# Attention with a fused feed-forward block: GpSimd adds four probability blocks instead of three, TensorE sums with one ones-product per head instead of two

**Profiler page.** One profiled execution on the slowest core, in us unless ns is written; L12 is line 12 of the kernel. 1 busy time (PEld: TensorE's weight loads), 2 busy tenths in 40 slices (PEclk: granted clock), 3 DMA queues, 4 the chain that ended last, 5 costly groups with the idle time before them and its releaser, 6 DMA issues.

```text
span 1076.1 us, 12708 instructions
## 1 busy us (share of the span) xinstructions
PE 995.7 (93%) x4512; PEld 717.5 (67%) x4512; DVE 663.8 (62%) x907; ACT 338.6 (31%) x541; POOL 285.1 (26%) x204
## 2 busy tenths in 40 slices
PE   2988999899998999977798999999999999999998
PEld 1754557555664557433486888888888888888886
DVE  6577775777667665677737356644576444854435
ACT  3234441445334432445413112222132222212120
POOL 3434451444544350568300004010040100401000
PEclk9998999989998999889899999999999999999999
DMA  7443243123513233342000011000111002010001
GB/s 234 102 95 79 52 106 79 50 69 80 133 64 78 59 98 100 93 161 79 1 1 0 1 40 40 5 35 1 40 39 39 0 0 58 20 40 1 40 40 78
DMA packets 26524, 62.60 MB, mean 58 GB/s; under 512 B 4496, under 2 KB 4752, under 8 KB 24336
## 3 DMA queue, kind: packets, MB, share of 16 engines
q1 hardware_dynamic: 25968, 61.89, 20.4%
q10 hardware_dynamic: 512, 0.13, 0.1%
HBM read 29.37 MB, written 7.34 MB: 34 GB/s over the span
## 4 chain that ended last, share of the span: by engine, by line
PE 73%; DVE 19%; issue 4%; ACT 2%; DMA 1%; POOL 1%; SPq 0%; DVEq 0%; ACTq 0%; POOLq 0%
PE bank L356 18%; PE bank L358 18%; PE bank L357 18%; PE bank L395 6%; PE bank L542 6%; PE bank L459 4%; DVE neg_max L931 4%; DVE recip L1014 3%; DVE x_in L911 1%; PE bank L499 1%; PE bank L500 1%; DVE pair_min L1132 1%; DVE h L1153 1%; DVE both L1137 1%; DVE xn L911 1%
## 5 line engine op out<-in xcount | busy, mean ns | idle before, releaser
L356 PE MATMUL bank<-xn2T_hi,gu_hi 128*128 128x512 f32 x512 | 199.9, 390 | 3.3 <-ACT silu L838 2.2
L358 PE MATMUL bank<-xn2T_hi,gu_lo 128*128 128x512 f32 x512 | 199.3, 389 | 0.0
L357 PE MATMUL bank<-xn2T_lo,gu_hi 128*128 128x512 f32 x512 | 199.2, 389 | 0.0
L931 DVE TENSOR_REDUCE neg_max<-bank 128x1 f32<-128x512 f32 x256 | 167.4, 686 | 50.3 <-PE bank L395 49.4
L787 ACT ACTIVATE probs<-bank 128x512 f32<-128x512 f32 x256 | 145.4, 596 | 158.2 <-PE bank L459 156.4
L1102 DVE TENSOR_TENSOR h<-bank,silu 128x512 f32<-128x512 f32 x64 | 43.7, 688 | 177.9 <-PE bank L358 177.7
L666 POOL TENSOR_TENSOR p_sum<-probs 128x512 f32<-128x512 f32 x64 | 80.2, 1279 | 237.2 <-ACT probs L787 237.2
L395 PE MATMUL bank<-stack 96*128 96x512 f32 x256 | 119.4, 469 | 13.6 <-DVE neg_max L931 12.3
L459 PE MATMUL bank<-stack 97*128 97x512 f32 x256 | 110.2, 433 | 3.6 <-DVE w_raw_o L939 2.2
L356 PEld LDWEIGHTS bank<-xn2T_hi,gu_hi 128*128 128x128 f32 x512 | 96.1, 188 | 24.5 <-ACT silu L838 2.6
L358 PEld LDWEIGHTS bank<-xn2T_hi,gu_lo 128*128 128x128 f32 x512 | 96.1, 188 | 20.0
(11 more groups left out here) (110 smaller groups left out, 1404.7 us busy)
## 6 DMA issues: line engine op xcount, KB each, us to landing
stack<-qk_parts SPq DMA_DIRECT2D x192, 128.0 KB, 2.4
gu_raw<-w_gu_in SPq DMA_DIRECT2D x16, 512.0 KB, 3.5
y<-x_in SPq DMA_DIRECT2D x4, 1024.0 KB, 4.8
dn_raw<-w_down_in SPq DMA_DIRECT2D x4, 1024.0 KB, 4.7
x_in<-x_in SPq DMA_DIRECT2D x12, 256.0 KB, 3.0
x_dram<-y SPq DMA_DIRECT2D x6, 512.0 KB, 2.8
y<-x_dram SPq DMA_DIRECT2D x3, 1024.0 KB, 5.5
x_out<-y SPq DMA_DIRECT2D x3, 1024.0 KB, 3.9
```

What stands on the lines that cost most here:

```text
L356: nc.tensor.matmul(dst, a_hi, b_hi, start=first, stop=False)
L357: nc.tensor.matmul(dst, a_hi, b_lo, start=False, stop=False)
L358: return nc.tensor.matmul(dst, a_lo, b_hi, start=False, stop=last)
L931: nc.vector.tensor_reduce(neg_max[:, par, u:u + 1], ps_m[u % 2][:], AX.X, ALU.max, negate=True)\
```

**Starting point.**

| what | before |
|---|---|
| time, median of 3 runs | 1076.0 us (1074.43 to 1076.43) |
| span of the profiled execution | 1076.1 us |
| TensorE matmuls busy | 995.7 us, 93% |
| VectorE busy | 663.8 us, 62% |
| ScalarE busy | 338.6 us, 31% |
| GpSimd busy | 285.1 us, 26% |
| GpSimd adds into `p_sum` (L666) | 64 of 1279 ns and 64 of 1320 ns |
| chain that ended last | PE 73%, DVE 19%, issue 4%, ACT 2% |

**Task.**

```python
def layer(x):                                   # x is 4 x 512 x 512, float32
    x = x + attention(layernorm(x))
    return x + ffn(layernorm(x))

def attention(x):                               # 16 heads of 32
    q, k, v = (split(lora_linear(x, W, b, B, A)) for W, b, B, A in (q_, k_, v_))
    scores = jnp.einsum('bhqd,bhkd->bhqk', q, k) * SCALE
    attn = jax.nn.softmax(scores, axis=-1)
    out = jnp.einsum('bhqk,bhkd->bhqd', attn, v)
    return lora_linear(join(out), Wo, bo, Bo, Ao)

def ffn(x):                                     # 512 -> 2048 -> 512
    h = jax.nn.silu(x @ w_gate) * (x @ w_up)
    return sparsify_2to4(h) @ w_down            # the 2 largest of every 4 kept
```

**Modification.** GpSimd's loop over blocks runs one step further, so that `p_sum` holds all four blocks (12 additions a slot instead of 8); TensorE's second ones-product is gone, and the first waits for all 12 additions. The waits of ScalarE before it overwrites a `probs` half now count the additions that read that half.

```diff
+ADDS = (KK - 1) * GH
...
-                    pe.wait_ge(psum_added, 2 * GH * (group + 1))
+                    pe.wait_ge(psum_added, ADDS * (group + 1))
                     for j in range(GH):
                         sums = ps_sum[j * HD:(j + 1) * HD, :]
-                        nc.tensor.matmul(sums, ones[:], p_sum[:, j, :], start=True, stop=False)
-                        last_mm = nc.tensor.matmul(sums, ones[:], probs[:, (KK - 1) % 2, j, :], start=False, stop=True)
+                        last_mm = nc.tensor.matmul(sums, ones[:], p_sum[:, j, :], start=True, stop=True)
                     last_mm.then_inc(sum_ready, 1)
...
-                    for kt in range(1, KK - 1):
+                    for kt in range(1, KK):
...
-                                pool.wait_ge(psum_added, 2 * GH * group + GH * (kt - 2) + j + 1)
+                                pool.wait_ge(psum_added, ADDS * group + GH * (kt - 2) + j + 1)
                                 a = p_sum[:, j, :]
                             nc.gpsimd.tensor_tensor(p_sum[:, j, :], a, probs[:, kt % 2, j, :], ALU.add)\
                                 .then_inc(psum_added, 1)
...
-                            if kt == 1:
-                                if j == 0:
-                                    act.wait_ge(sum_ready, group)
+                            if kt >= 2:
+                                act.wait_ge(psum_added, ADDS * group + j + 1)
                             else:
-                                act.wait_ge(psum_added, 2 * GH * group + (j + 1 if kt else j + 1 - GH))
+
+                                act.wait_ge(psum_added, ADDS * group + GH * (kt - 2) + j + 1)
```

**After the run.** Slower: a run takes 2.8% more time than it did.

| what | before | after |
|---|---|---|
| time, median of 4 runs | 1076.2 us (1074.4 to 1078.1) | 1107.2 us (1102.0 to 1109.4) |
| ratio of the times, 95% interval | | 1.0275 (1.0251 to 1.0300) |
| span of the profiled execution | 1076.1 us | 1107.6 us |
| GpSimd busy | 285.1 us | 363.8 us |
| VectorE idle ahead of the reciprocals, 15 times | 42.1 us | 69.4 us |

The account below looks back on a forecast made before the run. It took the moment the sums are ready at each attention slot's end as the bound: 3.6 us lost a batch, 14 for four, plus 1 or 2 for semaphores, last slot winning 0.9, about +14; 1090 us, between 1082 and 1101.

Parts of the forecast that it names:

- the moment of the sums is on the path with little slack: End of each attention slot: VectorE idles until the ones-products end, then takes 3.36 us for the reciprocal.
- GpSimd has the time but not at that moment: End of each slot: GpSimd is 26% busy, but four added additions, about 5.0 us, must follow block 2.
- strongest case against itself: All 16 slots: slack in the next slot's maxima absorbs delayed work, 0.9 us stay saved; about 1064 us; faster 0.04.
- slot 1 gain 0.5 us: Slot 1: additions end at 353.7 against a start at 353.34, 0.4 later, 0.9 saved, 0.5 won.
- slot 2, where 1.5 us were to be lost: Slot 2: additions end at 378.6 against a start at 376.19, 2.4 later, 1.5 lost.
- less 0.9 saved: End of each slot: removing one ones-product saves 0.90 us on the path, set against the later sums.
- 1.3 to 1.5 us lost in slots 0, 2 and 3: Late block 3 additions, less the saved product: slot 0 loses 1.3, slot 2 1.5, slot 3 taken as 1.3.
- a lower clock: Before the sums: TensorE's new idle time may lower its granted clock for some microseconds in each slot, moving the upper bound.
- the upper bound: Whole kernel: 1101 us, set further away because TensorE's granted clock may fall.
- probably wins 0.9: Very last slot: feed-forward matmuls between its scores, so it probably wins 0.9 us instead of losing.
- 14 predicted: Whole kernel: about +14 us in sum, from 3.6 us a batch, semaphores and the last slot; slower 0.93.
- The 1 or 2 us counted for handing over by semaphore: Whole kernel: handing over by semaphore at each slot adds 1 or 2 us.

**Why the prediction was right in direction and wrong in size.**

**The main cause of the 31 us.** At the end of a slot TensorE now waits for GpSimd to add the fourth block before it can make the sums, and VectorE's reciprocal and all that follows stand behind those sums. Two kernels that differ in that one wait alone, with the same additions and both ones-products (matmuls with a matrix of ones that sum over the partitions), took 1087.2 us without it and 1128.1 us with it. The two halves of the change taken apart cost +11 us (the additions with nobody waiting for them, 1087.2 us) and -13 us (one product left out, 1063.2 us), together -2 us; put together they cost +31 us (1107.2 us). The 33 us between are what it costs to put GpSimd's additions in front of the product.

**Right: where the time goes.** The prediction held that the moment of the sums is on the path with little slack, that GpSimd has the time but not at that moment, and that the wait outweighs the product saved. The trace after has TensorE idle for 31.8 us in all, 15 times, for those additions, and VectorE's idle time ahead of the reciprocals went from 42.1 to 69.4 us. The prediction's strongest case against itself had the wait absorbed and 0.9 us saved in all 16 slots, "about 1064 us" (16 times 0.9 off 1076 is 1062). A kernel with one product less and no additions to wait for did take 1063.2 us; with the wait none of it was left.

**Right for three batches: the difference between slots.** It had slot 1 gain 0.5 us, since its additions end about when its product used to start. It gained 0.3, 1.0 and 0.6 us in the first three batches. In the last batch the signs were the other way: slot 1 lost 1.0 us and slot 2, where 1.5 us were to be lost, gained 1.4. Together the two are 1.4 us off the forecast.

**Wrong: the term "less 0.9 saved".** The prediction took the product that is left at 0.90 us and so counted 1.3 to 1.5 us lost in slots 0, 2 and 3. The ten slots of this kind (slots 0, 2 and 3 of the first three batches and slot 0 of the last) lost 2.75 us each on average, 27.5 in all. TensorE stood idle for 2.3 to 2.5 us ahead of the product, its clock fell from 2.4 to 1.2 GHz, and in seven of the ten the whole product ran at that level, in 1.93 to 1.94 us. From the start of the sums to the reciprocal it is 1.87 us on average, against 2.02 with both products before: of the 0.9 us counted as saved, 0.15 were. That is 7.5 us over ten slots. With TensorE kept busy in the wait the product was back at 1.06 us and these slots lost 1.59 us each, close to the sum as predicted. The other 4.2 of the 11.7 us between the two kernels in these slots lie behind the product, where in three slots matmuls still ran at the lower clock. The prediction named a lower clock, but left it in the upper bound instead of in the term.

The fall isn't certain in any one slot. In an execution of the same code (only the last two slots of the kernel were put back in their old form), the product behind a wait of 2.50 us took 1.93 us in one slot (24.47 us) and behind a wait of 2.49 us 1.07 in the same slot a batch later (23.61 us). What decides between the two is not shown.

**Wrong: the last slot "probably wins 0.9".** It lost 7.1 us. The additions of block 3 in the slot before push GpSimd's splits of the feed-forward weights back, from 9.5 to 2.0 us ahead of that slot's reciprocal, so that they run into the last slot. Behind them stand its first additions, and behind those the inverse deviations that VectorE needs to normalise rows for the feed-forward block. VectorE waits 3.13 us for these (0.68 before), then one of its four normalising instructions takes 5.35 us (1.69 at most before, 0.55 for the median one) while GpSimd adds the next block. It is done 5.4 us later in the slot than before, and TensorE waits for its rows. ScalarE, which may not overwrite a block before it is added, is held 3.2 us in that slot, but it can't be the main way: with the added additions but TensorE not waiting for them it was held 1.1 us, and the slot still lost 6.2 us. In the changed kernel with its last two slots put back to eight additions and two products, the last one took 23.7 us instead of 31.9, and no normalising instruction took over 1.51 us. The prediction looked at GpSimd's busy share and at the end of a slot, not at what else stands in GpSimd's queue there.

**The sum redone.** 14 predicted, 12 for the clock (7.5 in the products, 4.2 behind them) and 8 for the last slot (7.1 lost where 0.9 was to be won) make 34, against 31.5 in the traces. The last slot's miss alone would have ended below the upper bound of 1101 us (1098), the clock's alone just above it (1102). The 1 or 2 us counted for handing over by semaphore had no row behind them: in slot 2 of the third batch 0.05 us lie between the end of the last addition (396.15) and the product (396.20).

**Open.** With the additions alone, about 7 us of the traced 13 lie outside the last slot and outside the waits, 3.7 of them in two slots at a lower granted clock. That GpSimd's additions cause this isn't shown; the changed kernel's four runs themselves spread over 7 us (1102.0 to 1109.4). Nor is it shown why one VectorE instruction took 5.35 us beside GpSimd's additions: no run moved the one away from the other.

**What to carry to other kernels.**

Work given to an idle engine is free only if its last part is ready when the consumer arrives: compare the end of the added chain with the start of its consumer in each slot, not the busy shares. When a wait is put in front of matmuls, price them at the lower clock: behind a wait of 2.3 to 2.5 us the product here took up to twice its time in most slots. And read what the helping engine has queued behind the new work; a late start there can hold a third engine a stage later, here VectorE by way of a small computation of 1.4 us. The additions moved here cost 1.3 us each on GpSimd for 128x512 values. The Trainium skill ("GPSIMD Engine Reference", section "3.1 Elementwise — side-by-side cycle accounting") has a two-input addition of 2048 float32 columns 1.96 times slower there than on VectorE. No run here makes that comparison.

**What the runs showed of the hardware that was not expected.**

- An idle time of TensorE of 2.48 us behind a busy stretch at a granted clock of 1.00 (388 to 393 us) was followed by a granted clock of 0.50; 2.0 us of matmuls later it was 0.72 on average over 1.8 us, then 1.00 again. Filled with 1.8 us of matmuls, the same wait left 0.8 us idle and the clock stayed at 1.00.
- A wait of the same length did not always have that effect. In the changed kernel with only its last two slots put back, waits of 2.33 to 2.50 us left the clock at 0.95 to 1.00 in the product in four of ten slots and at 0.50 in six; with all additions, both products and the wait, two waits of 2.87 us were followed by products at 1.00 (1.09 and 1.06 us).
- How long the lower clock lasts behind such a wait differs from slot to slot. After the product of slot 2, third batch, it was over within 1.8 us; after that of slot 3, second batch, the matmuls went on starting every 0.43 us (296.49, 296.91, 297.34) in place of 0.23. The 48.5 us from that reciprocal to the next had a mean granted clock of 0.92; the same stretch one batch earlier had 0.98 and took 46.6 us.
- A VectorE instruction on 128x512 values that took 0.55 us in the median took 5.35 us (537.05 to 542.40) while GpSimd made four additions (537.16 to 542.11). With the additions alone one such instruction took 5.36 us, at the same place; with the last two slots as before none took more than 1.51 us.
